# Two transformer blocks on one core: attention scores from 96-row stacks, or from natural halves in 32-row matmuls of four heads

**Profiler page.** One profiled execution on the slowest core, in us unless ns is written; L12 is line 12 of the kernel. 1 busy time (PEld: TensorE's weight loads), 2 busy tenths in 40 slices (PEclk: granted clock), 3 DMA queues, 4 the chain that ended last, 5 costly groups with the idle time before them and its releaser, 6 DMA issues.

```text
span 465.7 us, 9126 instructions; the slowest of 8 cores (458.9 to 465.7 us)
## 1 busy us (share of the span) xinstructions
PE 418.4 (90%) x3248; PEld 341.4 (73%) x3248; DVE 343.6 (74%) x758; ACT 266.8 (57%) x544; POOL 128.1 (28%) x138
## 2 busy tenths in 40 slices
PE   2989778988589999989999999999999999969995
PEld 1868677865378776569988788887887775659884
DVE  0787988998698888698764677787778895444555
ACT  8434533595246656547565586874567565336661
POOL 2341512022422010132235530015252000345661
PEclk9999957999775999899999999999999998959999
DMA  8778569475743241035887966625532700025761
GB/s 189 208 203 233 150 172 246 108 194 141 167 133 118 48 99 24 2 86 129 219 230 209 213 195 183 177 75 161 141 114 67 202 11 1 4 66 116 200 180 39
DMA packets 32902, 63.47 MB, mean 136 GB/s; under 512 B 4205, under 2 KB 4205, under 8 KB 32859
## 3 DMA queue, kind: packets, MB, share of 16 engines
q1 hardware_dynamic: 32859, 62.90, 51.7%
HBM read 54.74 MB, written 3.53 MB: 125 GB/s over the span
## 4 chain that ended last, share of the span: by engine, by line
PE 58%; DVE 18%; DMA 8%; ACT 5%; issue 4%; POOL 3%; SPq 2%; DVEq 0%; ACTq 0%
PE wk L66 7%; PE wk L68 7%; PE wk L67 7%; PE ps_s L797 6%; PE ps_o L817 5%; PE wk L767 5%; PE ps_o L820 5%; DMA sb_raw<-main 4%; DMA sb_craw<-ctxw 4%; PE wk L702 3%; DVE sb_raw L870 2%; PE ps_s L66 2%; PE ps_s L67 2%; PE ps_s L68 2%; DVE sb_xm L1017 2%
## 5 line engine op out<-in xcount | busy, mean ns | idle before, releaser
L1221 POOL TENSOR_TENSOR sb_w_lo_parts<-sb_raw,sb_w_hi_parts 128x512 fp32r<-128x512 f32 x63 | 83.6, 1339 | 148.1 <-ACT sb_w_hi_parts L1081 148.0
L1081 ACT ACTIVATE sb_w_hi_parts<-sb_raw 128x512 fp32r<-128x512 f32 x112 | 67.6, 628 | 35.6 <-DMA sb_raw<-main 30.3
L1165 ACT ACTIVATE sb_pt<-ps_s 125x448 f32<-125x448 f32 (+1 forms) x128 | 63.6, 542 | 39.4 <-PE ps_s L797 37.7
L996 DVE TENSOR_REDUCE sb_mx<-wk 112x1 f32<-112x376 f32 x128 | 61.5, 542 | 9.6 <-PE wk L767 9.2
L797 PE MATMUL ps_s<-sb_qst,sb_kstc 98*125 98x224 f32 (+1 forms) x256 | 47.3, 296 | 4.0 <-ACT sb_pt L1165 3.2
L797 PEld LDWEIGHTS ps_s<-sb_qst,sb_kstc 98*125 98x125 f32 (+1 forms) x256 | 36.6, 190 | 15.9 <-issue 6.2
L875 DVE TENSOR_TENSOR sb_w_lo_parts<-sb_raw,sb_w_hi_parts 128x512 fp32r<-128x512 f32 x49 | 36.7, 760 | 7.5 <-ACT sb_w_hi_parts L1081 6.7
L1039 DVE TENSOR_TENSOR sb_qst<-sb_xm,sb_qst 128x224 fp32r<-128x224 f32 x32 | 19.5, 610 | 30.3 <-ACT sb_qst L1186 30.3
L870 DVE CUSTOM_DVE_ANT_0 sb_raw<-sb_raw,sb_cond_row 128x512 f32<-128x512 f32 x48 | 36.4, 789 | 4.5 <-DMA sb_raw<-main 4.5
L767 PE MATMUL wk<-sb_kstc,sb_qst 96*112 96x376 f32 x128 | 37.7, 380 | 2.2 <-DVE sb_mx L996 0.7
L820 PE MATMUL ps_o<-sb_pt,sb_ones 125*32 125x224 f32 (+1 forms) x512 | 37.6, 366 | 0.0
(11 more groups left out here) (144 smaller groups left out, 1078.8 us busy)
## 6 DMA issues: line engine op xcount, KB each, us to landing
sb_raw<-main SPq DMA_DIRECT2D x160, 256.0 KB, 4.0
sb_kstc<-sb_srck SPq DMA_DIRECT2D x48, 93.8 KB, 3.3
sb_kstc<-kflat SPq DMA_DIRECT2D x12, 375.0 KB, 6.5
sb_craw<-ctxw SPq DMA_DIRECT2D x16, 256.0 KB, 3.6
kflat<-sb_srck SPq DMA_DIRECT2D x4, 750.0 KB, 5.6
sb_row_bias<-rows SPq DMA_DIRECT2D x4, 224.0 KB, 5.5
sb_ctx_raw<-ctx SPq DMA_DIRECT2D x1, 672.0 KB, 9.4
sb_ctx_raw<-ctx SPq DMA_DIRECT2D x1, 448.0 KB, 7.3
```

The source lines that it names most:

```text
L996: dve.tensor_reduce(mx2[:, u // 4, u // 2 % 2, u % 2:u % 2 + 1], wk[0:TP, b, 0:HALF], AX.X, ALU.max).then_inc(s.max_free, 1)
L1081: act.activation(split_chunk(c)[0], raw[:, i % RAW, :], ACT.Copy).then_inc(s.w_hi, 1)
L1165: act.activation(probs(p, g, c)[:, j, :, :], ps_s[0:kp, nth[e] % 2, 0:2 * N].rearrange("p (a n) -> p a n", a=2), ACT.Exp, scale=SCALE).the ...
L1221: pool.tensor_tensor(lo, raw[:, i % RAW, :], f32(hi), ALU.subtract).then_inc(s.w_lo_pool, 1)
```

**Timings so far.**

| | us |
|---|---|
| measured time, median of 3 runs (lowest to highest) | 480.02 (476.59 to 480.67) |
| span of the profiled execution (slowest core) | 465.7 |
| span of the eight cores | 458.9 to 465.7 |
| busy in the span: TensorE, VectorE, ScalarE, GpSimd | 418.4, 343.6, 266.8, 128.1 |
| granted TensorE clock, mean of that core | 0.940 |
| moved by DMA | 63.47 MB, mean 136 GB/s |

**Task.**

```python
# block 0
xn = adaln(x, cond, ln1);  q, k, v = split(xn @ qkv_w.T)
x = x + attn(rope(q), rope(k), v) @ sa_out_w.T
xn = adaln(x, cond, ln2)
x = x + attn(rope(xn @ q_w.T), rope(ctx @ k_w.T), ctx @ v_w.T) @ ca_out_w.T
x = x + gelu(adaln(x, cond, ln3) @ ffn_w1.T + b1) @ ffn_w2.T + b2
# block 1: the same stages with W_qkv, W_proj, W_qc, W_kvc, W_cproj, W_mlp1, W_mlp2,
# biases, shift/scale/gate from silu(cond) @ W_mod, and layer norms of x and of ctx

def attn(q, k, v):                       # per head, scale = 32 ** -0.5
    w = softmax(einsum('bhqd,bhkd->bhqk', q, k) * scale)
    return einsum('bhqk,bhkd->bqhd', w, v)
```

**Change tried.** The stacks go. Each group keeps its natural 128 rows (four heads of 32) as a high and a low half; `m` and `s` issue the three passes as separate matmuls of 32 rows, one for each of four heads in turn, each head writing its own PSUM bank. So `m` and `s` handle four heads in one event and take four banks; the pool has six banks, shared with all else. The selector matmuls, their copies, the context keys' transfers and their DRAM tensor are gone. The maxima of four heads are turned together and subtracted by a two-row matmul per head with weights of -1. The row sums are transposed in 32x32 blocks, the reciprocal is taken on 7 columns, and a second transpose spreads it out. In block 1 the halves of queries and keys are taken directly from PSUM with the bias. The weights have 6 raw and 10 split slots (3 raw slots for those of the context), and ORDER and the shares of VectorE and GpSimd in the low halves are new.

```diff
-RAW, SLOTS = 5, 7
-CRAW, CSLOTS = 2, 5
-KSLOTS = 3
-WORK_BANKS, Y_BANKS = 4, (2, 3)
+RAW, SLOTS = 6, 10
+CRAW, CSLOTS = 3, 5
+WORK_BANKS, Y_BANKS, U_BANKS = 6, (2, 3), (4, 5)
...
-            elif e[0] in ("x", "ctx", "f", "fc", "k", "t", "v", "vc", "gate", "m") or (e[0] == "y" and e[2] == 0):
-                wide = 2 if e[0] in ("v", "y") else 1
+            elif e[0] in ("x", "ctx", "f", "fc", "t", "v", "vc", "gate", "m", "s") or (e[0] == "y" and e[2] == 0):
+                wide = 2 if e[0] in ("v", "y") else HG if e[0] in ("m", "s") else 1
...
-        selector = sb("selector", [P, HG * 7 * HD], F32R)
+        minus = sb("minus", [P, CP], F32R)
...
-        kstc = sb("kstc", [P, KSLOTS, HG, NC], F32R)
-        qst = sb("qst", [P, 2, HG, N], F32R)
+        kept_keys = sb("kept_keys", [P, NG, 2, NC], F32R)
+        qst = sb("qst", [P, 4, HG, N], F32R)
+        halves = qst.rearrange("p a h n -> p (a h n)").rearrange("p (u b n) -> p u b n", u=8, b=2)
+        shift = sb("shift", [P, 2, N], F32R)
...
-                elif kind == "kf":
...
-                        for h in range(HG) if g in STRAIGHT else ():
-                            sp.dma_start(f32(kstc[HD * row:HD * (row + 1), g % KSLOTS, h, :]), f32(srck[HD * h:HD * (h + 1), part, :])).then_inc(s.kf_in[g % KSLOTS], 16)
...
-                elif kind == "k":
...
-                            mm = pe.matmul(to[0:STACK, jj * N:(jj + 1) * N], selector[:, c0:c0 + STACK], src[:, unit(e), part, :],
-                                           start=(part == 0), stop=(part == 1))
...
+                elif kind == "m":
...
+                    to = [bank(e, j) for j in range(HG)]
+                    tiles = ((i // 2, MCOLS[i % 2], HALF, 0),) if p in CROSS else ((0, 0, N, 0), (1, 0, N, N))
+                    for q, c0, width, at_ in tiles:
+                        for n_, (a, b) in enumerate(((0, 0), (0, 1), (1, 0))):
+                            for j in range(HG):
+                                rows = slice(HD * j, HD * (j + 1))
+                                mm = pe.matmul(to[j][0:TP, at_:at_ + width], queries[rows, a, q * TP:(q + 1) * TP], keys[rows, b, c0:c0 + width],
+                                               start=(n_ == 0), stop=(n_ == 2))
+                                if n_ == 2 and at_ == tiles[-1][3]:
+                                    mm.then_inc(s.max_full, 1)
...
+                elif kind == "s":
...
+                    to = [bank(e, j) for j in range(HG)]
+                    for k in range(2):
+                        kt = 2 * c + k
+                        for n_, (a, b) in enumerate(((0, 0), (1, 0), (0, 1))):
+                            for j in range(HG):
+                                rows = slice(HD * j, HD * (j + 1))
+                                pe.matmul(to[j][0:kp, k * N:(k + 1) * N], keys[rows, a, kt * kp:(kt + 1) * kp], queries[rows, b, :], start=(n_ == 0), stop=False)
+                        for j in range(HG):
+                            rows = slice(HD * j, HD * j + 2)
+                            mm = pe.matmul(to[j][0:kp, k * N:(k + 1) * N], minus[rows, 0:kp], down[rows, :], start=False, stop=True)
+                            if k:
+                                mm.then_inc(s.s_full, 1)
...
-                    dve.reciprocal(rec, ps_sum).then_inc(s.a_rec, 1)
+                    dve.transpose(turned, ps_sum).then_inc(s.sums_turned, 1)
+                    dve.wait_ge(s.sums_turned, at("sums_turned", e))
+                    dve.reciprocal(few[:], turned.rearrange("p (b n) -> p b n", b=N // HD)[:, :, 0]).then_inc(s.sums_rec, 1)
+                    dve.wait_ge(s.sums_rec, at("sums_rec", e))
+                    dve.transpose(rec, few[:].unsqueeze(2).broadcast_to([P, N // HD, HD])).then_inc(s.a_rec, 1)
```

More of the change, by code:

```diff
@@ L134 @@
[L134 to L137, removed]
+    w="VPPVVVVPVPVPPPVPVVVVPPPPVVVPPVVPVVPVPVPVVPPPPVPPVPPVPVVPVPVPPVVPPPPVPPVPVPVPPPPVPPPVVPVVVPVVPPVPPVPPPVVPVVVPVPVV",
+    cw="VPVPVPVPPPPPPPPV",
+    hc="VVVPVPPP",
+    x="PVVVPPPVVVVV",
+    d="PPPPPPVPPPPPVPPP",
 )
@@ L154, in events_by_kind @@
         ctx=[(layer, i) for layer in layers for i in range(CT)], fc=ctx_keys, hc=ctx_keys,
-        kw=[(layer, g) for layer in layers for g in range(NG) if g not in STRAIGHT], kf=[(layer, g) for layer in layers for g in range(NG)],
         vc=[(layer, i) for layer in layers for i in range(CT)], ln=tiles, nrm=tiles, x=tiles, rb=[(p,) for p in RB_ROWS], f=projections, h=projections,
-        k=[e + (i,) for e in projections for i in range(2)], v=[(p,) for p in own],
-        m=[(p, g, u) for p, g in groups for u in range(4 * HG if p in cross else HG)], t=[(p, g, half) for p, g in groups for half in range(2)],
-        s=[e + (j,) for e in ctx_tiles for j in range(HG)], a=ctx_tiles,
+        v=[(p,) for p in own],
+        m=[(p, g, i) for p, g in groups for i in range(4 if p in cross else 1)], t=groups,
+        s=ctx_tiles, a=ctx_tiles,
         o=groups, d=groups,
@@ L227, in __init__ @@
         self.f_lo = new("f_lo")
-        self.k_full = new("k_full")
-        self.k_out = new("k_out")
         self.fc_full = new("fc_full")
@@ L251, in __init__ @@
         self.av_done = new("av_done")
+        self.sums_turned = new("sums_turned")
+        self.sums_rec = new("sums_rec")
         self.a_rec = new("a_rec")
@@ L275, in __init__ @@
         self.ctx_rest = new("ctx_rest")
-        self.kw_out = new("kw_out")
-        self.kf_in = [new(f"kf_in{i}") for i in range(KSLOTS)]
         self.rb_in = new("rb_in")
@@ L301, in counts @@
     if kind == "f":
-        return dict(f_full=1, f_cos=1, f_shuf=1, f_sin=1, f_flat=1) if layer == 0 else dict(f_full=1, f_cos=1)
+        return dict(f_full=1, f_cos=1, f_shuf=1, f_sin=1, f_flat=1) if layer == 0 else dict(f_full=1)
     if kind == "fc":
-        return dict(fc_full=1, fc_cos=1, fc_shuf=1, fc_sin=1, fc_flat=1) if layer == 0 else dict(fc_full=1, fc_cos=1)
+        return dict(fc_full=1, fc_cos=1, fc_shuf=1, fc_sin=1, fc_flat=1) if layer == 0 else dict(fc_full=1)
     if kind == "m":
[L306 to L309, removed]
+        cross = p in CROSS
+        last = not cross or e[3] == 3
+        return dict(max_full=HG, max_free=HG, m_rows=int(last and cross), m_top=int(last), m_ready=int(last))
     if kind == "y":
@@ L339, in __init__ @@
         oldest, in_ffn = list(range(WORK_BANKS)), False
+        self.u_held = {}
         for e in self.events:
@@ L346, in __init__ @@
             seen[group] = self.nth[e] + 1
+            if e[0] == "u" and e[2] == 0:
+                in_ffn = True
+                self.u_held[e[1]] = [last.get(b) for b in U_BANKS]
             if e[0] == "dn" and e[2] == 0:
-                in_ffn = True
                 self.banks[e] = list(Y_BANKS)
-            elif e[0] in ("x", "ctx", "f", "fc", "k", "t", "v", "vc", "gate", "m") or (e[0] == "y" and e[2] == 0):
-                wide = 2 if e[0] in ("v", "y") else 1
-                self.banks[e] = [b for b in oldest if not (in_ffn and b in Y_BANKS)][:wide]
+            elif e[0] in ("x", "ctx", "f", "fc", "t", "v", "vc", "gate", "m", "s") or (e[0] == "y" and e[2] == 0):
+                wide = 2 if e[0] in ("v", "y") else HG if e[0] in ("m", "s") else 1
+                self.banks[e] = [b for b in oldest if not (in_ffn and b in Y_BANKS + U_BANKS)][:wide]
             elif e[0] == "r" and e[1] % 3 == 2 and e[2] == TT - 1:
@@ L532, in bank_free, with query_halves, key_halves, halves_of @@
             if kind == "m":
-                return [(s.max_free, at("max_free", u))]
+                return [(s.max_free, at("max_free", u, j))]
+            if kind == "s":
+                return [(s.s_free, at("s_free", u, j))]
             r = ("r", u[1], j)
             return [(s.y_gated, at("y_gated", r)) if u[1] == 3 else (s.y_sum, at("y_sum", r))]
[L537 to L554, removed]
         def unit(e):
             return nth[("f",) + e[1:4]] % 2
+        def query_halves(p, g):
+            return halves[:, g if p in CROSS else 2 * g + 1]
+        def key_halves(p, g):
+            return kept_keys[:, g] if p in CROSS else halves[:, 2 * g]
+        def halves_of(e):
+            return query_halves(*e[1:3]) if e[3] == "Q" else key_halves(*e[1:3])
         def probs(p, g, c):
-            slot = nth[("s", p, g, c, 0)] // HG % 2
+            slot = nth["a", p, g, c] % 2
             return pt_all[0:CP if p % 3 == 1 else TP, slot]
@@ L690, in _ @@
                     mm.then_inc(s.f_full, 1)
[L691 to L704 removed]
+                elif kind == "m":
+                    _, p, g, i = e
+                    pe.wait_ge(s.f_lo, at("f_lo", ("h", p, g, "Q")))
+                    if p in CROSS:
+                        for part in range(2):
+                            pe.wait_ge(*lo_ready(("hc", p // 3, g, part)))
+                    keys, queries = key_halves(p, g), query_halves(p, g)
+                    to = [bank(e, j) for j in range(HG)]
[8 more added lines that the diff above has]
```

(108 more changed lines are left out.)

181 lines of the change are left out of this document (48 added, 133 removed).

**Forecast.** TensorE was taken to set the pace in the cross attentions, with VectorE close behind. Cross 0, selectors -13, passes +9, transfers -5 counted, reciprocals -4, bytes and slots -3, bank waits +6: about -10, 470 us, range 448 to 496.

**Outcome.** Slower: a run takes 1.8% more time than it did.

The changed kernel takes 489.66 us (483.57 to 494.90) where the kernel before takes 479.0 us in the same series. Two of its four executions (492.97 and 494.90 us) ran in a slower state of the chip; the ratio of the fast ones is put at 1.0185, with a 95% interval of 1.0118 to 1.0253. The other two, 483.57 and 486.35 us, lie 1.0 and 1.5% above 479.0 us. So it is slower, by 1 to 3%, not faster.

What follows compares the result with a forecast made beforehand.

Steps and rivals of the forecast that it cites:

- the cross-attentions, forecast as even: Both cross-attentions: 11.2 to 15.9 us a group, 90 to 127 us in all instead of 108, so change 0.
- the cost to fear: Score steps: granularity, as each takes four of six banks and must wait for two banks of the step before.
- a maximum step: Cross-attention score step: stays bound by four reductions, 4 x 0.542 = 2.2 us; four such steps a group.
- an exponential step: Cross-attention score step: 32 matmuls of 0.026 to 0.074 us plus two exponentials, 1.9 to 3.5 us; three a group.
- some overlap: Cross-attention groups: three overlaps of 1.1 us, subtracted from the sum of the maximum and exponential steps.
- the old 108 us: Kernel before: both cross attentions together, with the first from about 136 to 190 us, 13.5 us for each group.
- The way to slower: Quarter matmuls at 0.074 us, VectorE and ScalarE idle in turn: cross +19, others +10, less gains, about 495 us; slower 0.30.
- The price of a quarter-height matmul: Score products: 0.026 us if four truly run side by side, 0.074 us if no better than attend matmuls.
- The gain in the self-attentions: Self-attentions: selectors gone -13 us, new passes +9, four-bank waits +6; other savings counted separately.
- Removal of the stacks' transfers: Start of the kernel, chain held from 57 to 66 us: -8 us, of which perhaps 5 count.
- fewer bytes and more weight slots: Weight loading, no stage named: -3 us.
- The reciprocal: Ends of some groups' chains: most of the 1.57 us reciprocal removed, -4 us in all.

Runs made afterwards that it cites:

- the control: The changed kernel with the row sums' matmuls accumulating into the values' bank, leaving one PSUM bank empty; 486.74 us, ratio 1.0395 to the kernel before.

**Why the prediction was wrong.**

**The main cause of the outcome.** The change made the kernel slower (ratio 1.0185; 481.8 us for 465.7 in the profiled executions) because a score step of the cross-attentions claims four of six PSUM banks at once, so TensorE, VectorE and ScalarE take turns. The two cross-attentions lost 37.4 us in the profiled executions, and 33.6 us of this is added idle time of TensorE; the other stages gained 21.3 us together, mostly the first one. Giving the pool a seventh bank, with the same matmuls in the same order (in a version that leaves the separate row sums out), took 18.6 us off the whole kernel, 486.74 to 468.19 us, and 23.1 us off these two stages. Taking one bank away from the score steps added 21.3 us to the same two stages. Work, matmul count and order were the same in these runs; only the banks differed.

One bank more does not give everything back. The two stages then take 182.9 us where the kernel before takes 166.4 us, and TensorE is still idle for 33.1 us of them (10.1 us before): a step still waits for one evacuation. No run gave the pool two whole steps of banks, so how much of the last 16.5 us is also a matter of banks stays open.

**The step that failed: the cross-attentions, forecast as even.** The forecast named the four-bank steps as the cost to fear, and then priced them as if each kind of step had its own pace: 2.2 us for a maximum step, set by four reductions, and 1.9 to 3.5 us for an exponential step, less some overlap, so 90 to 127 us for eight groups, with the old 108 us in the middle. That takes the engines' times side by side. But a step cannot fill its banks before two evacuations of the step before are done, and those cannot start before that step was filled, so the times add up; the chain reads 0.97 us of exponentials, 0.14 us without a recorded cause, 0.78 us of matmuls, 1.01 us of maxima, and again. VectorE's idle time ahead of its maxima went from 9.6 to 29.7 us. The two stages came out 37.4 us longer where 0 was forecast. (The old 108 us was also read low: it takes the first one's 54 us, from 136 to 190 us, twice, while the second runs for about 65 us, from 336 to 401 us.) A bound taken from one engine's busy time holds only while that engine always has a filled bank.

The Trainium skill points the same way: its page "TensorEngine Tiling (Array Packing)", section "Gotcha 1: PSUM Pressure", states that row tiling increases the pressure on PSUM, and that different row tiles write to different banks. The runs agree: one bank more or less moved the two stages by -23.1 and +21.3 us.

**The way to slower was right in kind, and too small.** The forecast's own strongest case against it was quarter-height matmuls and four-bank steps that leave VectorE and ScalarE idle in turn, 495 us; the kernel took 489.66 us. It gave the cross-attentions +19 us in that case; they took +37.4 us. It also gave the other stages +10 us for their own four-bank steps, less the gains; they came out 21.3 us shorter. That its 495 us, and the stated range, lie close to the measured time is luck: two errors cancelled.

**The clock was left out.** With the waits TensorE's granted clock in the two stages fell from 0.86 and 0.98 to 0.81 and 0.88. The seventh bank brought idle time down by 10.4 us and busy time, for the same matmuls, by 12.6 us while the granted clock rose (0.78 to 0.87 and 0.89 to 0.92), so the waits cost about as much again through the clock. What the clock costs without the waits stays open: twelve matmuls on constants put ahead of each score step raised it to 0.95 and 1.00, but the two stages took 19 us more, with TensorE busy 53.7 us longer.

**The price of a quarter-height matmul was in range.** Forecast: 0.026 to 0.074 us, from matmuls of 224 columns. Measured at a granted clock of 1.00: 0.78 us for a maximum step of twelve, 0.065 us each, with 376 columns; and for an exponential step of 32, with 224 columns, 1.18 us, 0.037 us each:

```profile
126.94 0.52 PE wk L694 x10
127.47 0.11 PE wk L697 x2
127.58 0.32 PE wk L694 x11
127.90 0.22 PE wk L697 x4
```

When two heads went at a time instead of four, with the same six banks, the idle time of the two stages fell from 43.7 to 13.7 us, but the stages came back by 8.2 us only: on two strips side by side instead of four the same matmuls kept TensorE busy 21.8 us longer.

**The gain in the self-attentions came, but not for all the reasons given.** The forecast was about -10 us for them and the rest. The first stage became 19.4 us shorter, the second self-attention 1.5 us longer. Removal of the stacks' transfers was given 5 us at the start. With transfers of that size, count and place put back, but nothing waiting for them, the first stage took 101.3 us instead of 101.4 us: their load on the queue was worth nothing there. The wait for their issue and landing, 57 to 66 us in the chain before, was not put back, so what it was worth stays open. The load was worth something later: the feed-forward, self- and cross-attention that followed the first cross-attention grew by 4.2, 3.4 and 5.6 us with the transfers, and the whole kernel went to 1.0555 of the kernel before where the control stood at 1.0395.

What did make the first stage shorter is read from the traces and was not isolated by a run. The largest difference is in the waits for weights. In the kernel before, the first stage's chain has 31.5 us of weight transfers; these are the longest:

```profile
3.07 9.39 DMA sb_craw<-ctxw
...
17.53 7.45 DMA sb_craw<-ctxw
...
38.57 7.33 DMA sb_raw<-main
...
90.88 4.84 DMA sb_raw<-main
```

In the kernel after it has none, only the load of the context:

```profile
2.05 6.75 DMA sb_ctx_raw<-ctx
```

The forecast gave fewer bytes and more weight slots 3 us. The selector matmuls' 11.7 us of busy time are gone too; TensorE was busy 14.5 us less in this stage and ScalarE 22.5 us less. Part of the gain is only work that moved: four of 32 context key products (each of three matmuls, 6.4 us busy in all, at the lower clock) now run in the first cross-attention, and four of 20 modulation rows run later.

**The reciprocal.** It took 1.555 us. Its three instructions now take 1.03 us together:

```profile
L974 DVE STREAM_TRANSPOSE sb_xm<-ps_o 128x224 f32<-128x224 f32 x16 | 6.6, 412 | 22.9 <-PE ps_o L771 22.9
...
L978 DVE STREAM_TRANSPOSE sb_xm<-sb_few 128x224 f32<-128x224 f32 x16 | 6.6, 412 | 0.5
...
L976 DVE RECIPROCAL sb_few<-sb_xm 128x7 f32<-128x7 f32 x16 | 3.2, 201 | 0.6
```

At 0.53 us for each of 16 groups that is 8.5 us less work for VectorE, which is busy for 335 of the 481.8 us. What this is worth in time, forecast at 4 us, was not isolated.

**What to carry to other kernels.**

When a step takes several buffers at once, write down one turn of it (fill, signal, the evacuations that the next step needs) before comparing engines' busy times; here, with four banks a step and a pool of six, that turn was the pace, though no engine was busy all the time. Look for it in the profile as engines that wait for each other mutually, and test it by giving the pool one buffer more or less with nothing else changed. Where the granted clock falls with TensorE's waits, look for their price in its busy time too: here 10.4 us less idle time came with 12.6 us less busy time for the same matmuls.

**What the runs showed of the hardware.**

A step that stands alone costs more than its share of a longer run. Three passes of 376 columns that stand alone took 0.77 us from the first start to the last end at a granted clock of 1.00, with twelve matmuls on four strips or with six on two. Twelve on two strips, six passes without a wait between them, took 0.94 us and not twice 0.77. In the kernel before, eight selector matmuls of 224 columns on the whole array were 0.83 us together, 0.104 us each.

With twelve matmuls on constants put ahead of each score step, the two cross-attentions ran at a granted clock of 0.95 and 1.00 instead of 0.78 and 0.89, though these matmuls compute nothing that is used.
